# A blocked FIR filter on TensorE: Toeplitz tiles of 128 rows against tiles of 64 rows in pairs

### Which function is being tuned?

```python
def causal_dwconv(x, w):
    B, L, C = x.shape
    K = w.shape[-1]
    y = jax.lax.conv_general_dilated(jnp.transpose(x, (0, 2, 1)), w[:, None, :], (1,), [(K - 1, 0)], feature_group_count=C)
    return jnp.transpose(y, (0, 2, 1))
...
local_long = causal_dwconv(v_in, fir_long.reshape(-1, fir_long.shape[-1])).reshape(B, L, H, dv)
local_short = causal_dwconv(v_in, fir_short.reshape(-1, fir_short.shape[-1])).reshape(B, L, H, dv)
```

### What was edited?

A token tile of 128 is worked on as two halves of 64 tokens. A Toeplitz row has 128 values for each filter (64 outputs in the own half, 64 in the half after), where it had 200; the same 64 rows stand on both halves of the partitions. The own product is two products of 64 rows by 64 columns, on the low and on the high partitions. The older product adds the low half's part to the high outputs, and the high half's part to the low outputs of the tile after. chan and both kinds of PSUM banks become three deep, and the own products of a group are put ahead of the older products of the group before. pad_d has rows of 320 values, where it had 528.

```diff
--- before.py
+++ after.py
@@ -32,9 +32,9 @@
 FLOOR = 0.02
 E_CONST = 2.718281828459045
 NM = 6
-REACH = FL + 8
-WT = P + REACH
-PAD = P + 2 * WT
+HC = P // 2
+WT = 2 * HC
+PAD = HC + 2 * WT
 CH = 16
 
 
@@ -207,8 +207,8 @@
             sp.dma_start(small_bias[:, 3 * H:4 * H], w["bres"].partition_broadcast(P)).then_inc(late_in, 16)
             sp.dma_start(static_tmp[:, :], w["res_logit"].partition_broadcast(P)).then_inc(late_in, 16)
             for c in range(CD):
-                sp.dma_start(pad[:, c, P - 1:P - 1 + FL], w["fir_long"][c * P:(c + 1) * P, :]).then_inc(late_in, 16)
-                sp.dma_start(pad[:, c, WT + P - 1:WT + P - 1 + FS], w["fir_short"][c * P:(c + 1) * P, :]).then_inc(late_in, 16)
+                sp.dma_start(pad[:, c, HC - 1:HC - 1 + FL], w["fir_long"][c * P:(c + 1) * P, :]).then_inc(late_in, 16)
+                sp.dma_start(pad[:, c, WT + HC - 1:WT + HC - 1 + FS], w["fir_short"][c * P:(c + 1) * P, :]).then_inc(late_in, 16)
             sp.wait_ge(late_in, 16 * (2 + 2 * CD))
             for c in range(CD):
                 sp.dma_start(pad_d[c * P:(c + 1) * P],
@@ -712,7 +712,7 @@
             return ctx.enter_context(nc.semaphore(name))
 
         toep = [sb(f"toep{i}", [P, GC, 2, WT]) for i in range(NTOEP)]
-        chan = [sb(f"chan{i}", [P, GC, NT]) for i in range(2)]
+        chan = [sb(f"chan{i}", [P, GC, NT]) for i in range(NTOEP)]
         short = [sb(f"short{i}", [P, NT, CH]) for i in range(2)]
         def inversion(who, depth):
 
@@ -721,12 +721,14 @@
                     sb(f"inv_{who}", [P, BLK, BLK]), sb(f"prod_{who}", [P, BLK * BLK // 4]))
 
         dve_inversion, pool_inversion = inversion("dve", 3), inversion("pool", 2)
-        bank = [ctx.enter_context(nc.psum_tensor(f"mix_bank{i}", [P, 512], F32)) for i in range(4)]
-        long_bank, short_bank = bank[0:2], bank[2:4]
+        bank = [ctx.enter_context(nc.psum_tensor(f"mix_bank{i}", [P, 512], F32)) for i in range(2 * NTOEP)]
+        long_bank, short_bank = bank[0:NTOEP], bank[NTOEP:]
 
         v_in = [sem(f"v_in{i}") for i in range(2)]
         toep_in = [sem(f"toep_in{i}") for i in range(NTOEP)]
         chan_ready = sem("chan_ready")
+        own_ready = sem("own_ready")
+        waits_passed = sem("mix_waits_passed")
         conv_ready = sem("conv_ready")
         conv_free = sem("conv_free")
         short_out = [sem(f"short_out{i}") for i in range(2)]
@@ -752,9 +754,9 @@
 
             def load_toeplitz(g, t):
                 if not isinstance(g, int) or g >= NTOEP:
-                    sp.wait_ge(conv_ready, g + 1 - NTOEP)
+                    sp.wait_ge(conv_ready, (g + 1 - NTOEP) * 2)
                 for b in range(NBLK):
-                    start = P - 1 - b * BLK
+                    start = HC - 1 - b * BLK % HC
                     rows = pad_rows[bass.ds(g * GC, GC), start:start + 2 * WT]
                     src = bass.AP(rows.tensor, rows.offset, [[PAD - 1, BLK]] + [list(d) for d in rows.ap])
                     sp.dma_start(toep[t][b * BLK:(b + 1) * BLK, :, :, :].rearrange("p c k t -> p c (k t)"), src)\
@@ -858,14 +860,14 @@
 
             def gather(g):
 
-                act.activation(chan[g % 2][:, :, :].rearrange("p c t -> p t c"), time_buf[:, :, g * GC:(g + 1) * GC],
+                act.activation(chan[g % NTOEP][:, :, :].rearrange("p c t -> p t c"), time_buf[:, :, g * GC:(g + 1) * GC],
                                ACT.Copy).then_inc(chan_ready, 1)
 
             def evacuate(g):
-                u, half, place = g % 2, g // GPS % 2, g % GPS
-                act.wait_ge(conv_ready, g + 1)
-                if g + 2 < GROUPS:
-                    gather(g + 2)
+                u, half, place = g % NTOEP, g // GPS % 2, g % GPS
+                act.wait_ge(conv_ready, g * 2 + 2)
+                if g + NTOEP < GROUPS:
+                    gather(g + NTOEP)
                 act.activation(time_buf[:, :, g * GC:(g + 1) * GC],
                                long_bank[u][:, 0:GC * NT].rearrange("p (c t) -> p t c", c=GC), ACT.Copy)\
                     .then_inc(conv_free, 1)
@@ -887,8 +889,8 @@
             for s in range(3):
                 fetch(s)
             act.wait_ge(v_in[0], 16 * 8)
-            gather(0)
-            gather(1)
+            for g in range(NTOEP):
+                gather(g)
             load_v(act, 1)
             due = {2: 0, 4: 1, 5: 2, 7: 3, 9: 4, 10: 5, 12: 6, 14: 7}
             for h in range(SLABS):
@@ -909,29 +911,49 @@
         @block.tensor
         def _(pe):
 
-            def convolve(g, u, t, rounds):
-                pe.wait_ge(toep_in[t], rounds * 16 * NBLK + 16 * NBLK)
+            low, high = slice(0, HC), slice(HC, P)
+
+            def own_half(g, u, rounds):
+
+                pe.wait_ge(toep_in[u], rounds * 16 * NBLK + 16 * NBLK)
                 pe.wait_ge(chan_ready, g + 1)
-                if not isinstance(g, int) or g >= 2:
-                    pe.wait_ge(conv_free, g * 2 - 2)
-                for kind, bank_u in enumerate((long_bank[u], short_bank[u])):
+                if not isinstance(g, int) or g >= NTOEP:
+                    pe.wait_ge(conv_free, g * 2 - 2 * NTOEP + 2)
+                pe.sem_inc(waits_passed, 1)
+                for made, kind in ((long_bank[u], 0), (short_bank[u], 1)):
                     for c in range(GC):
-                        before = chan[u][:, c, :].rearrange("p (b t) -> p b t", t=TPB)[:, :, 0:TPB - 1]
-                        sums = bank_u[:, c * NT:(c + 1) * NT]
-                        pe.matmul(sums, toep[t][:, c, kind, 0:P], chan[u][:, c, :], start=True, stop=True)
-                        ins = pe.matmul(sums[0:REACH, :].rearrange("p (b t) -> p b t", t=TPB)[:, :, 1:TPB],
-                                        toep[t][:, c, kind, P:WT], before, start=False, stop=True,
-                                        skip_group_check=True)
-                ins.then_inc(conv_ready, 1)
-
-            STEP = 2 * NTOEP
-            for k in range(STEP):
-                convolve(k, k % 2, k % NTOEP, k // NTOEP)
-            with pe.Fori(0, GROUPS // STEP - 1) as i:
-                for k in range(STEP):
-                    convolve(i * STEP + STEP + k, k % 2, k % NTOEP, i * 2 + 2 + k // NTOEP)
-            for g in range(GROUPS // STEP * STEP, GROUPS):
-                convolve(g, g % 2, g % NTOEP, g // NTOEP)
+                        last = [pe.matmul(made[rows, c * NT:(c + 1) * NT], toep[u][rows, c, kind, 0:HC],
+                                          chan[u][rows, c, :], start=(c == 0), stop=False, skip_group_check=True)
+                                for rows in (low, high)]
+                for ins in last:
+                    ins.then_inc(own_ready, 1)
+
+            def older_half(g, u):
+
+                pe.wait_ge(own_ready, g * 2 + 2)
+                pe.sem_inc(waits_passed, 1)
+                for made, kind in ((long_bank[u], 0), (short_bank[u], 1)):
+                    for c in range(GC):
+                        into = made[:, c * NT:(c + 1) * NT].rearrange("p (b t) -> p b t", t=TPB)
+                        seen = chan[u][:, c, :].rearrange("p (b t) -> p b t", t=TPB)
+                        last = [pe.matmul(into[outs, :, late:], toep[u][rows, c, kind, HC:WT], seen[rows, :, 0:TPB - late],
+                                          start=False, stop=True, skip_group_check=True)
+                                for rows, outs, late in ((low, high, 0), (high, low, 1))]
+                for ins in last:
+                    ins.then_inc(conv_ready, 1)
+
+            own_half(0, 0, 0)
+            for g in range(NTOEP):
+                own_half(g + 1, (g + 1) % NTOEP, (g + 1) // NTOEP)
+                older_half(g, g)
+            with pe.Fori(0, GROUPS // NTOEP - 2) as i:
+                for k in range(NTOEP):
+                    own_half(i * NTOEP + NTOEP + k + 1, (k + 1) % NTOEP, i + 1 + (k + 1) // NTOEP)
+                    older_half(i * NTOEP + NTOEP + k, k)
+            for g in range((GROUPS // NTOEP - 1) * NTOEP, GROUPS):
+                if g + 1 < GROUPS:
+                    own_half(g + 1, (g + 1) % NTOEP, (g + 1) // NTOEP)
+                older_half(g, g % NTOEP)
 
 
 def phase_recur(nc, x, w, out, NB, TPB, NT, ident, token_tab, time_buf, xnT_d, qkT_d, k_d, v_d, s_d, inv_d):
```

### What does the profiler show before the change?

How to read it: one execution, slowest core, us unless ns; L and a number is a source line. 1 busy time by engine, 2 the same in 40 slices (tenths; PEclk the granted TensorE clock), 3 DMA queues, 4 the chain that set the end, 5 groups by cost and what they waited for, 6 DMA issues and landing times.

```text
span 2713.3 us, 73659 instructions
## 1 busy us (share of the span) xinstructions
PE 2387.6 (88%) x22820; PEld 1786.5 (66%) x22820; DVE 2143.5 (79%) x5766; ACT 1525.7 (56%) x4005; POOL 1775.9 (65%) x1494
## 2 busy tenths in 40 slices
PE   4999999991487675999999999999999999999997
PEld 2555555551487664777777777777777777777775
DVE  5899999986948995677787778778778777777784
ACT  3878888881243242565555555555555565556552
POOL 2455555545888850477777777777777777777775
PEclk9999999995699887899999999999999999999996
DMA  9555555547999876234434433443444344434431
GB/s 337 196 181 179 196 201 186 184 166 223 258 285 276 226 212 172 66 88 110 95 94 105 110 93 94 106 108 94 92 110 104 97 93 110 101 95 98 110 88 39
DMA packets 643090, 391.99 MB, mean 144 GB/s; under 512 B 425209, under 2 KB 591810, under 8 KB 636866
## 3 DMA queue, kind: packets, MB, share of 16 engines
q1 hardware_dynamic: 613458, 332.03, 46.2%
q10 hardware_dynamic: 22704, 34.75, 3.8%
q0 software_dynamic: 6848, 24.24, 3.0%
HBM read 239.14 MB, written 151.78 MB: 144 GB/s over the span
## 4 chain that ended last, share of the span: by engine, by line
PE 50%; DVE 4%; issue 3%; ACT 2%; POOL 0%; SPq 0%; DVEq 0%; DMA 0%; POOLq 0%; ACTq 0%
PE rec_bank L1969 6%; PE rec_bank L1910 5%; PE rec_bank L2002 5%; PE rec_bank L2012 4%; PE rec_bank L2045 4%; PE rec_bank L1951 3%; PE rec_bank L1981 3%; PE rec_bank L2047 3%; PE rec_bank L2094 3%; PE rec_bank L2036 2%; PE rec_bank L1956 2%; PE rec_bank L1991 2%; ACT resid L1776 2%; PE rec_bank L1927 1%; PE rec_bank L1940 1%
## 5 line engine op out<-in xcount | busy, mean ns | idle before, releaser
L401 DVE SCALAR_TENSOR_TENSOR acc<-pre,taps,acc 128x512 f32<-128x512 f32 x576 | 396.9, 747 | 35.9 <-ACT acc L496 35.9
L603 PE MATMUL bank<-xnT,w_qkv 128*128 128x512 f32 x768 | 363.3, 610 | 12.4 <-ACT xnT L486 11.1
L921 PE MATMUL mix_bank<-chan,toep 128*128 128x128 f32 x1024 | 222.5, 301 | 160.0 <-ACT short L872 72.1
L1390 POOL TENSOR_TENSOR roots<-ssq,half_exp 128x24 f32<-128x24 f32 x64 | 277.6, 4338 | 20.7 <-DVE ssq L1511 20.7
L921 PEld LDWEIGHTS mix_bank<-chan,toep 128*128 128x128 f32 x1024 | 168.0, 206 | 166.9 <-issue 109.1
L1776 ACT ACTIVATE resid<-rec_bank 64x256 f32<-64x256 f32 x256 | 96.7, 378 | 318.9 <-PE rec_bank L1969 313.5
L323 POOL TENSOR_TENSOR sq<-qkvT 128x1024 f32<-128x1024 f32 x32 | 60.3, 1884 | 290.4 <-ACT qkvT L507 290.4
L603 PEld LDWEIGHTS bank<-xnT,w_qkv 128*128 128x128 f32 x768 | 137.3, 192 | 147.5 <-issue 122.6
L861 ACT ACTIVATE chan<-time_buf 128x512 f32<-128x512 f32 x64 | 70.6, 1107 | 272.5 <-PE mix_bank L922 134.7
L1370 POOL TENSOR_TENSOR mixed<-short,w_short 128x512 f32<-128x512 f32 x64 | 66.7, 1042 | 235.5 <-DVE w_short L1632 235.5
L922 PE MATMUL mix_bank<-chan,toep 128*72 128x112 f32 x1024 | 193.1, 272 | 0.0
(11 more groups left out here) (219 smaller groups left out, 6999.5 us busy)
## 6 DMA issues: line engine op xcount, KB each, us to landing
toep<-pad_d SPq DMA_DIRECT2D x256, 200.0 KB, 6.0
qkT_d<-qkvT SPq DMA_DIRECT2D x32, 1024.0 KB, 4.3
qkT<-qkT_d SPq DMA_DIRECT2D x64, 512.0 KB, 3.8
pad_d<-pad SPq DMA_DIRECT2D x2, 8448.0 KB, 40.4
xin<-in_x POOLq DMA_DIRECT2D x32, 512.0 KB, 4.4
xnT_d<-xnT SPq DMA_DIRECT2D x32, 512.0 KB, 3.6
v_d<-v_tok SPq DMA_DIRECT2D x32, 512.0 KB, 2.9
k_d<-k_tok SPq DMA_DIRECT2D x32, 512.0 KB, 3.7
```

The source lines that it names most:

```text
L401: dve.scalar_tensor_tensor(acc[u][:, m, :], pre[u][:, m, j:j + ST], taps[:, m, j:j + 1], acc[u][:, m, :], ALU.mult, ALU.add).then_inc(tap_ ...
L603: ins = pe.matmul(proj_bank[m % 2][:, :], w_qkv[:, c, m * P:(m + 1) * P], xnT[u][:, c, :], start=(c == 0), stop=(c == CD - 1))
L921: pe.matmul(sums, toep[t][:, c, kind, 0:P], chan[u][:, c, :], start=True, stop=True)
L1390: pool.tensor_tensor(roots[:, 0:3, :], ssq[:, 0:3, :], half_exp[:, 0:3, :], ALU.pow)\
```

### How fast was the old version?

| what | us |
|---|---|
| median of 3 runs | 2725.15 |
| the profiled execution's own time | 2714.97 |
| its span | 2713.3 |
| TensorE busy over the span | 2387.6 |
| VectorE busy over the span | 2143.5 |
| 14 to 40 us: TensorE busy; DMA share, rate | 16.17; 1.04, 382 GB/s |
| 40 to 68 us: TensorE busy; DMA share, rate | 15.99; 1.05, 393 GB/s |
| 740 to 800 us: TensorE busy, granted clock; DMA share, rate | 49.48, 0.97; 1.04, 283 GB/s |
| 700 to 1040 us: longest wait of VectorE, for scale_dve (L788) | 39.7 |
| start of VectorE's last operation in the middle phase (L813) | 1049.6 |
| six steps within one group, each a product of 128 columns (L921) and one of 112 (L922), by the starts | 854.89 to 857.46 |
| bytes of one group's Toeplitz load (4 transfers of 200 KB) | 800 KB |

### Faster or slower?

The kernel now needs 0.62% less time.

The kernel takes 2709.45 us (median of 5 runs, 2706.35 to 2713.93) against 2725.15 us before: ratio 0.9938, 95% interval 0.9922 to 0.9954. That is 15.7 us less.

The account below looks back on a forecast made before the run. Transfers filling pad_d bound the start and VectorE's inversions, waiting for the fourth block, the FIR stage's end; 10 us at the start plus net 3 us in the stage made 13 us of 2725, so 2712 us, range 2694 to 2733.

Parts of the forecast that it names:

- The 16.9 MB of the prediction: Start of the kernel: size given for pad_d before the change, shrinking to 10.5 MB, some 17 us less transfer.
- The start is bound by transfers, and about 10 us of the 17 us less transfer reach the end.: Filling pad_d, 14 to 68 us: DMA engines full; about 10 us gained, since TensorE sets the pace from 68 us.
- In the FIR stage VectorE's nine inversions set the end, by way of the block fetched after the fifth slab.: FIR stage: inversions end it at about 1051.7 us; their one gap is a 39.7 us wait for the fourth block.
- A group takes 4.5 us in place of 4.3, 3 us longer over 16 groups.: FIR stage, first slab's store to fifth's: period of a group rises from 4.3 to 4.5 us, costing 3 us.
- the 4.2 us of products: TensorE in the FIR stage: 16 pairs a group at about 0.26 us each, 0.8 us slower than 3.4 us.
- A group's loads must land within about one group's time.: FIR stage: loads get about one group's time, no longer two, as the next group's first half is put ahead.
- The first slab comes 6 us earlier, by fewer bytes beside the v load and three groups ready.: Start of the FIR stage: first slab 6 us earlier, by fewer bytes beside the v load and three groups ready.
- The second reason: Start of the FIR stage: three groups ready, one of two reasons given for the first slab coming 6 us earlier.
- Net 3 us in the stage.: FIR stage: first slab 6 us earlier, 16 groups 3 us longer, so 3 us gained.
- The strongest way to a slower end: FIR stage: loads miss the window, 5.5 us a group, fifth slab 13 us late, end near 2740 us; slower overall 0.17.

Follow-up runs that it names:

- plain order: Changed kernel with a group's own products directly ahead of its older products, not ahead of the group before's older ones: 2703.48 us, ratio 0.9903 to the kernel before.

### Why was the prediction right?

The main cause of the 15.7 us is the store of the padded taps at the start of the kernel. pad_d, the padded copy of the taps in DRAM, shrank from 17.3 to 10.5 MB (256 channels, 32 copies, rows of 528 and 320 values of 4 bytes), and the first phase ended 10.5 us earlier in the profiled executions. The 16.9 MB of the prediction added two transfers of 8448 KB as if a KB were 1000 bytes; 17.5 us less transfer in place of 17 changes nothing in its forecast. With rows of 528 values put back alone, everything else as after the change, the kernel took 2723.6 us, against 2726.5 us for the kernel before in the same session (ratio 0.9987, 0.9974 to 1.0). That is 14 us over the 2709.45 us that the changed kernel took in its own session. The trace shows where: with the long rows ScalarE waits 11.7 us for the first store of xnT (the normalised input, transposed), with the short ones not at all, and the slower of the two transfers into the table lands 34.4 us after its issue and no longer 52.7.

- *The start is bound by transfers, and about 10 us of the 17 us less transfer reach the end.* Held, at 10.5 us in the first pair of traces. Over all traces the phase took 639.6 to 643.1 us with the long rows and 626.2 to 629.7 us with the short ones, 13 us by the means, so the 10 us were rather low. TensorE's work from 40 to 68 us rose from 15.99 to 25.80 us.
- *In the FIR stage VectorE's nine inversions set the end, by way of the block fetched after the fifth slab.* Held, with the last operation ending at 1051.5 us before the change, where the prediction had 1051.7. Fetching that block one slab earlier, and nothing else, made the middle phase 8.4 us shorter.
- *A group takes 4.5 us in place of 4.3, 3 us longer over 16 groups.* The period held in the trace after the change (4.48 against 4.34 us, 2.3 us longer over the 16 groups). It is less steady than that sounds: with the same products and loads it was 4.60 us with the store put back, and 4.96 us where the fourth block was fetched a slab earlier. One term in it was mis-sized, the 4.2 us of products: 16 pairs take 3.33 us at a granted clock of 1.0, 0.21 us a pair and not 0.26. It had been halved from products of 256 columns on 64 rows by 128 columns, another shape. The 4.5 us left 0.3 us for waits beside 4.2 us of products; measured were 1.1 us of waits and, over the 16 groups, 3.4 us of products. That the sum came out is luck. Two products of 64 rows and 64 columns do take the time of one; one after another, at the 0.21 us that a product took before the change (0.43 us for two), 32 would need 6.8 us. The Trainium skill, TensorEngine Tiling (Array Packing), Key Properties, states that different tiles can execute weight loads and matmuls in parallel; with that the trace agrees, with 0.21 us for two products where one took 0.21 before.
- *A group's loads must land within about one group's time.* This, and not the products, sets the 4.48 us. A load can start when the group three before is done and is needed after one more group: twice the period is one group's products and the load. With 3.33 us of products that gives an estimate of 5.6 us for the load with 128 values a row, from its buffer being free to its rows having landed. With 200 values (period 5.79 us) it gives 7.5 us, as the products took 4.04 us there, at a granted clock of 0.82. In plain order, where the load has two groups' time, the period was 3.88 us, though TensorE then waits 0.17 us within each group. Plain order also gives ScalarE more time to empty the banks, but that was not what TensorE waited for: in the trace after the change the own products that start at 762.87 us, after a wait of 1.80 us, had their banks empty since 757.1 us.
- *The first slab comes 6 us earlier, by fewer bytes beside the v load and three groups ready.* The size held: 7.3 us from ScalarE's first work on v, 8.4 from the phase's start. The second reason fell. ScalarE was free of issuing the v load 31.2 us after its first work and no longer 38.8, and from there the slab took 13.2 us, where it took 12.8 before. With the old row length, three banks and the new order the first slab took 52.5 us, as before the change (51.7).
- *Net 3 us in the stage.* By the fetch it was 6.1, and 3.8 more as the block landed sooner; of 9.9 us the phase kept 3.9. So 3 us was close because one gain left out and one loss left out nearly cancel. What was not foreseen is that the inversions lose some of what they gain. Beside GpSimd's inversions one took VectorE 42 to 47 us, alone 28.1 us, and a chain that starts sooner has more of itself beside them: its four blocks took 181.1 us in place of 175.0, and 187.3 us when fetched earlier still. GpSimd's last inversion ended 8 us ahead of the eighth block's start before the change and 3.4 us ahead of it after; by 28.1 and 45 us a block that is an estimate of 3 of the 6 us. Why a block beside GpSimd took up to 47 us there and 44 to 46 before is not settled. The Trainium skill, GPSIMD Engine Reference, Specifications, has GpSimd share its SBUF interfaces with VectorE, with contention for VectorE instructions of two SBUF inputs; these inversions are such, and the trace agrees with 28.1 against 42 to 47 us, though no run here separates that cause from others.
- *The strongest way to a slower end: the loads miss the window at 5.5 us a group, later slabs pass VectorE's chain, 2740 us.* The mechanism is real and was priced too low: with the old row length in the new order the period was 5.79 us, the slabs did set the end, and the kernel took 2771.8 us. It left out TensorE's clock, which was lower beside the longer waits: of the 1.3 us by which the period exceeds 4.48 us, about half is longer waits and half slower products, 4.04 in place of 3.40 us a group at a granted clock of 0.82 in place of 0.98. The change avoids it only by its shorter rows.

How large the stage's own gain is stays open: with the store alone put back the kernel was 2.9 us faster than before, with an interval of 0 to 7 us, and two traces give 3.9 and 5.0 us. That it is small beside the start's is shown.

### What carries over to other kernels?

A change to one stage's tiles can pay mostly in a stage that nobody meant: ask what else its sizes set, here a table written once at the start, while the transfers were the limit. When work is put ahead in the order, count the time that its loads have left; three buffers of which one is needed a step earlier are worth two. And where two engines wait for each other at fixed places, find the one hand-over that makes the gap; moving it by one slab, one number, made the phase 8.4 us shorter, more than the 3.9 us of the redesign.

### What did the runs show of the hardware?

Two TensorE products on different halves of the rows, which write different halves of the partitions of the same PSUM bank, take 0.21 us together for 128 columns each (the mean of 16 pairs, in half of which one product had 112 columns); before the change a product of 128 columns on all rows and one of 112 took 0.43 us one after the other. A DMA share below 1 does not mean that loads don't bind: with the old row length it was 0.81 from 745 to 805 us, and TensorE waited 85.7 us for Toeplitz rows from 700 to 1060 us. In that run TensorE's clock was lower beside the longer waits: after 3.56 us without a product, 13 own products took 2.99 us at a granted clock of 0.51, near the 1.2 GHz level, where 13 took 1.64 us at 1.0, the 2.4 GHz level, behind a wait of 2.75 us after the change. An inversion on VectorE took 28.1 us alone and up to 47 us beside GpSimd.
